# Attention and expert kernel on one core: VectorE makes the low part of the next batch's transposed input one step later

## What was changed

VectorE's subtraction for the low part of `hTk` leaves the end of the third step of a batch and goes into the fourth step, behind `bias(1)` and ahead of `bias(2)`, with its wait for the high part. The operands, the sizes and the number of operations stay as they are, and no other engine's program is edited.

```diff
@@ in VectorE's step @@
-                new = at % NHG == 2 and w_at(at) < B
+                new = at % NHG == 3 and w_at(at) < B
                 par = (w_at(at) + 1) % 2
...
                 bias(0)
                 bias(1)
+                if new:
+                    dve.wait_ge(hTk_high, w + 2)
+                    low(hTk[:, par, LO, :], banks[:, AUX, 0:T], hTk[:, par, HI, :]).then_inc(hT_copied, 1)
                 ln2(at, w, 0)
...
                     last.then_inc(h2_last, 1)
-                if new:
-                    dve.wait_ge(hTk_high, w + 2)
-                    low(hTk[:, par, LO, :], banks[:, AUX, 0:T], hTk[:, par, HI, :]).then_inc(hT_copied, 1)
                 if at == STEPS - 1:
```

## What the kernel has to compute

```python
h = _layernorm(x, axis=-1) * (1 + ca) + sa          # x: (8, 256, 128)
q = jnp.einsum('btc,hcd->bhtd', h, Wq)
k = jnp.einsum('btc,hcd->bhtd', h, Wk)
v = jnp.einsum('btc,hcd->bhtd', h, Wv)
scores = jnp.einsum('bhtd,bhsd->bhts', q, k) * scale + bias[None]
scores = jnp.where(causal[None, None], scores, -jnp.inf)
w = jax.nn.softmax(scores, axis=-1)
out = jnp.einsum('bhts,bhsd->bhtd', w, v)
x = x + ga * (out.transpose(0, 2, 1, 3).reshape(8, 256, 1024) @ Wp + bp)
...
```

## Baseline

| | |
|---|---|
| time, median of 3 runs | 438.27 us (437.82 to 438.34) |
| the profiled execution's own time | 436.78 us |
| its span | 435.0 us |
| granted TensorE clock, mean | 0.931 |
| TensorE busy | 361.8 us (83%) |
| VectorE busy | 336.9 us (77%) |
| ScalarE busy | 280.9 us (65%) |
| GpSimd busy | 199.6 us (46%) |
| VectorE's share of the chain that ended last | 15% |

### Profiler output for the unedited kernel

One profiled execution on the slowest core, in us unless ns is written; L12 is line 12 of the kernel. 1 busy time (PEld: TensorE's weight loads), 2 busy tenths in 40 slices (PEclk: granted clock), 3 DMA queues, 4 the chain that ended last, 5 costly groups with the idle time before them and its releaser, 6 DMA issues.

```text
span 435.0 us, 8053 instructions
## 1 busy us (share of the span) xinstructions
PE 361.8 (83%) x2552; PEld 316.5 (73%) x2552; DVE 336.9 (77%) x1301; ACT 280.9 (65%) x850; POOL 199.6 (46%) x216
## 2 busy tenths in 40 slices
PE   2478999999999999999999999999856758999200
PEld 0366889998999899899899999988755634887100
DVE  3868798899989989989989989986777684343167
ACT  1338878887898898798888888887420042564103
POOL 4037687754445435444364364265230017777500
PEclk9969999999999999999999999999979859999755
DMA  9996000000000000000000000000089303360053
GB/s 189 272 348 123 0 2 2 1 2 2 1 2 1 2 2 1 2 1 2 0 2 2 0 2 2 0 2 1 3 195 326 62 2 43 49 32 31 0 193 97
DMA packets 35226, 21.74 MB, mean 50 GB/s; under 512 B 16584, under 2 KB 32344, under 8 KB 35056
## 3 DMA queue, kind: packets, MB, share of 16 engines
q1 hardware_dynamic: 31888, 18.32, 15.9%
q0 software_dynamic: 1280, 1.67, 3.7%
q10 hardware_dynamic: 2016, 1.25, 1.0%
HBM read 16.64 MB, written 5.57 MB: 51 GB/s over the span
## 4 chain that ended last, share of the span: by engine, by line
PE 63%; DVE 15%; ACT 6%; DMA 6%; issue 4%; POOL 3%; SPq 2%; POOLq 0%; ACTq 0%; DVEq 0%
PE banks L823 15%; PE banks L825 14%; PE banks L824 14%; PE banks L864 8%; PE banks L1064 4%; DMA mod<-mod_dram 2%; ACT S L644 2%; DVE kT L1236 2%; PE banks L998 2%; DVE S L1231 2%; DMA y_got<-ye_dram 1%; SPq L422 1%; POOL S L540 1%; ACT pT L657 1%; DMA xe_sb<-h_dram,token_of 1%
## 5 line engine op out<-in xcount | busy, mean ns | idle before, releaser
L540 POOL TENSOR_TENSOR S<-S,rowinv 128x512 f32<-128x512 f32 x64 | 94.0, 1469 | 123.3 <-DVE rowinv L1258 123.2
L644 ACT ACTIVATE S<-S,rowmin 128x128 f32<-128x128 f32 (+1 forms) x256 | 113.6, 447 | 34.2 <-DVE rowmin L1231 34.2
L1231 DVE CUSTOM_DVE_ANT_0 S<-banks,bias_sb 128x128 f32<-128x128 f32 (+1 forms) x256 | 76.0, 353 | 14.3 <-PE banks L825 14.2
L1236 DVE TENSOR_TENSOR pT<-banks,pT 128x512 fp32r<-128x512 f32 x96 | 65.7, 684 | 5.8 <-ACT pT L657 5.3
L864 PE MATMUL banks<-ident,S 128*128 128x128 f32 x384 | 57.7, 273 | 3.6 <-DVE pT L1236 2.7
L657 ACT ACTIVATE pT<-banks 128x512 fp32r<-128x512 f32 x96 | 56.2, 585 | 1.4 <-PE banks L864 1.4
L644 ACT ACTIVATION_READ_ACCUMULATOR S<-S,rowmin 128x1 f32 x256 | 48.9, 191 | 0.0
L687 ACT ACTIVATE kT<-banks 128x512 fp32r<-128x512 f32 x64 | 37.2, 597 | 16.5 <-PE banks L825 13.9
L864 PEld LDWEIGHTS banks<-ident,S 128*128 128x128 f32 x384 | 44.0, 139 | 5.1 <-DVE pT L1236 3.7
L1236 DVE TENSOR_TENSOR kT<-banks,kT 128x512 fp32r<-128x512 f32 x64 | 42.5, 685 | 4.8 <-ACT kT L687 3.6
L1236 DVE TENSOR_TENSOR u_r<-banks,u_r 128x512 fp32r<-128x512 f32 x64 | 43.4, 679 | 3.1 <-ACT u_r L669 3.1
(11 more groups left out here) (275 smaller groups left out, 859.5 us busy)
## 6 DMA issues: line engine op xcount, KB each, us to landing
mod<-mod_dram SPq DMA_DIRECT2D x1, 2304.0 KB, 10.6
bias_sb<-band_dram SPq DMA_DIRECT2D x1, 2048.0 KB, 10.3
y_got<-in_L_ffn_W_dram SPq DMA_DIRECT2D x1, 2048.0 KB, 13.7
ye_dram<-zeros SPq DMA_DIRECT2D x1, 1024.0 KB, 13.2
h_dram<-hn SPq DMA_DIRECT2D x1, 1024.0 KB, 7.1
ye_dram<-hn SPq DMA_DIRECT2D x1, 1024.0 KB, 9.0
y_got<-ye_dram ACTq DMA_DIRECT2D x2, 512.0 KB, 6.0
xr<-in_L_attn_x_dram SPq DMA_DIRECT2D x1, 896.0 KB, 8.5
```

Of the source, the lines that this page charges most:

```text
L540: t_(part, part, rowinv[:, r, HG * k:HG * k + HG].unsqueeze(2) .to_broadcast([P, HG, hi - lo]), op=ALU.mult).then_inc(normed, 1)
L644: nc.scalar.activation(part, part, ACT.Exp, scale=-1.0, bias=rowmin[:, r, k:k + 1], accum_out=rowsum[:, r, k:k + 1]).then_inc(expd, 1)
L1231: v.tensor_tensor_reduce(out=dst, in0=src, in1=row, scale=-1.0, scalar=3e38, op0=ALU.add, op1=ALU.min, accum_out=rowmin[:, r, col:col + 1] ...
L1236: return v.tensor_tensor(dst, src, high.bitcast(f32), op=ALU.subtract)
```

## Timing with the edit

Faster: a run takes 0.58% less time than it did.

| | before | after |
|---|---|---|
| time, median of 6 runs each | 437.93 us (437.78 to 438.34) | 435.54 us (434.93 to 436.94) |
| ratio, 95% interval | 1 | 0.9942 (0.9926 to 0.9959) |
| span of the profiled execution | 435.0 us | 433.2 us |
| that execution's own time | 436.78 us | 434.93 us |
| TensorE busy | 361.8 us | 359.8 us |

The kernel is faster. The ratio is worth 0.0058 x 437.93 = 2.5 us, with an interval of 1.8 to 3.2 us; the two profiled executions differ by 1.85 us in their own times. The profiled execution of the kernel after is the fastest of its six runs, and that of the kernel before (436.78 us) was 1.0 us faster than the fastest of the six beside it.

What follows compares the result with a forecast made beforehand. The prediction took TensorE to bound the attention, with few bubbles. Six to seven steps at 0.3 us, taken as 1.9 us, off 438.3 us gave 436.4 us, range 435.4 to 437.9 us.

Steps and rivals of the forecast that it cites:

- The size of the operation: Subtraction ahead of the first score group: holds VectorE 0.34 us, not the listed 0.42 us, so that group finishes 0.34 us earlier.
- the 0.38 us bubble: TensorE's weight load idle before the third score group, at the end of a batch's third step; nearly all of it goes.
- The payback in VectorE's idle time: Between second and third score groups, VectorE's 0.29 us idle absorbs the subtraction; third group starts some 0.25 us earlier.
- The prediction's rival: VectorE limits from third score group to fourth step's end; 0.2 us lost per step, about 439.9 us; chance of slower 0.05.
- The count of steps: Of eight moves, six to seven steps gain 0.3 us each; the first two batches have less to gain.
- the sum, 438.3 - 1.9 = 436.4 us: Whole kernel: base time 438.3 us less the 1.9 us gain from the moved subtractions gives the forecast time.
- the term: Total gain of the moved subtractions over the kernel: 1.8 to 2.1 us, taken as 1.9 us.

## Review

### Why the prediction was right in its mechanism, and where its sum was short

**The main cause is the time that the subtraction held VectorE ahead of the first score group.** TensorE's third score group goes into the bank that the first group's four VectorE operations must have read, and they stood behind the subtraction. With the subtraction out of their way the last of the four starts 0.28 us earlier, TensorE starts the third group 0.46 us after the transposes ahead of it instead of 0.74 us, and a batch takes 33.86 us instead of 34.14 us. Up to this matmul the batches of the two kernels agree to 0.01 us. The third group needs the whole bank: the Trainium skill, "PSUM — Partial Sum Buffer", section "PSUM: the matmul accumulator", says that one matmul's output takes at most one bank, 512 float32 columns, and the trace agrees, since each of these matmuls is listed with 512 columns.

**That this path had no slack is shown by adding to it.** With the subtraction made twice in its old place five batches took 172.37 us instead of 170.68 us: 0.34 us more each, with the time of the whole 0.72% up.

**The size of the operation was nearly right.** The prediction counted 0.34 us, the distance to the next operation's start, and not the 0.42 us listed, and said that the first group would be done 0.34 us earlier. Adding a subtraction did cost 0.34 us, but taking it away gave 0.28 us. The first operation of the group now starts 0.12 us after the start of the two-column operation ahead of it (106.98 to 107.10 us), where the subtraction had started after 0.08 us (107.30 to 107.38 us), and the starts of its four operations are spread over 0.64 us instead of 0.62 us. The Trainium skill, "Perfetto Trace Analysis", section "Per-instruction lifecycle: what the profiler-reported window actually captures", says that a VectorE bar ends with the acknowledged write while the next operation may begin to fetch before it. The trace of the kernel before agrees: a bar of 0.42 us from 107.38 us, and the next bar at 107.72 us.

**"Nearly all of the 0.38 us bubble goes" was a little too much.** The spacing fell to 0.46 us, and 0.35 us is what stands there without a wait. The first group's last operation ran from 107.74 to 108.02 us and TensorE started at 108.08 us, 0.06 us behind it (before: 108.62 and 108.69 us), so it still waits for VectorE by 0.11 us a batch, a wait that the list of waits does not show. It is not the subtraction: with two columns of it in the new place a batch took 33.85 us.

**The payback in VectorE's idle time came as said.** VectorE's 0.29 us of idle time before the third score group went, the group started soon after the low part (109.09 us after 108.64 us), and nothing came later on TensorE. The order within the two groups does not matter: with the low part between the first and the second group the batch was 33.85 us. The idle time does matter: with the low part behind the third group the bubble went as well (0.47 us), but VectorE was late with its later work, TensorE lost 0.06 us and 0.08 us at two places further on, and a batch took 34.00 us, so half of the gain was given back. That TensorE's two losses come from VectorE is inferred from their place. The prediction's rival, that VectorE might become the limit over the rest of the step, was the right fear for that place, and wrong for the one that the change chose.

**The count of steps was right, and part of its agreement with the traces is luck.** The prediction took six to seven steps at 0.3 us, 1.9 us in all. Six steps gave 0.28 us each by the spacing, the first, which has less in VectorE's queue, 0.18 us, and the second none (its spacing was 0.35 us already): 6 x 0.28 + 0.18 = 1.86 us. The two profiled executions differ by 1.85 us, but not by these eight steps alone. Of the 1.85 us, 0.12 us arose ahead of the first moved subtraction (the first transposes of a next input stand at 34.34 us before and 34.22 us after), and from the third score group of the last of the eight steps to the end the kernel after took 0.12 us more (length 155.66 us before, 155.78 us after; the other columns are busy times of PE, PEld, DVE, ACT and POOL, the granted clock, DMA share and GB/s):

```profile
279.37:435.03 155.66, 103.73 (x809) 84.85 (x809) 94.90 (x363) 61.54 (x154) 61.44 (x61) 0.84 0.32 72
```

```profile
277.40:433.18 155.78, 102.55 (x811) 84.34 (x809) 95.03 (x364) 61.53 (x154) 61.35 (x61) 0.84 0.32 72
```

**The step that failed is the sum, 438.3 - 1.9 = 436.4 us.** It took the eight steps for the whole difference between timed runs, put everything outside them at nothing, and took its base from three runs. The timed runs show 2.5 us by the ratio (1.8 to 3.2 us) where the term is 1.9 us, and the six runs of before have a median of 437.93 us where the base is 438.3 us. The measured ratio times 437.93 us gives 435.39 us, just below the low end of the range of 435.4 to 437.9 us; the median of the kernel after is 435.54 us.

By the traces, the 0.6 us that the term lacks lie outside the eight steps. The profiled execution of the kernel before took 436.78 us, which is 1.15 us below the median of its timed runs; that of the kernel after took 434.93 us, 0.61 us below its median. So the two traces compare one of the best executions of each kernel, and the usual execution of the kernel before loses 0.54 us more against its best. In the experiments the times go with TensorE's granted clock: 19 executions of the kernel before had mean granted clocks of 0.922 to 0.941 with a median of 0.925; the two at 0.940 and 0.941 took 437.50 and 437.12 us, the other seventeen 438.07 to 441.15 us. Ten executions of the two kernels with a batch of 33.85 us (the low part between the first and second group, and two columns of it) had a median clock of 0.932 and took 434.85 to 437.10 us. So the shorter batches go with a higher clock there. That they cause it is not shown, and the clocks of the six executions beside the kernel after are not on record, so the cause of the missing 0.6 us stays open.

### What to carry to other kernels

Where a queue feeds two consumers, look for the operation whose result nobody reads soon but which stands ahead of one that releases the busiest engine's bank; move it behind the releasing operation, into idle time of its own engine. Count what it holds its engine for (start to next start) as the most that the move can give (here 0.28 us of 0.34 us came), and test the path by doubling the operation in place: if the period grows by exactly its length, it is all on the path. Put it no later than that idle time: a place after it gave back half.

### What the runs showed that was not expected

- The same work takes different times from trace to trace. The stretch from the third score group of the last of the eight steps to the end holds the same work of TensorE in all six kernels; it took 155.66 us before, 155.78 us after, and 156.04 us with two columns of the low part, all at a mean granted clock of 0.84, but 156.99 us with the low part behind the third group, 157.02 us with the subtraction made twice and 157.58 us with the low part behind the first group, all at 0.82. (These clocks are means over both levels, 1.2 and 2.4 GHz.) The differences of up to 1.9 us are nearly as much as the whole gain.
- The kernel before took 437.78 to 438.34 us in the six runs beside the kernel after, and 437.12 to 441.15 us in the 19 runs of the experiments, while the kernels with the shorter batch had nearly the same medians in both (435.54, 435.42 and 435.42 us). The ratios of the experiments (0.9911 and 0.9917) are worth 3.9 and 3.6 us, more than eight batches of 0.27 us account for; the length of a batch is the steadier measure.
- With the subtraction made twice the kernel was 3.2 us slower (2.1 to 4.2 us), where eight times 0.34 us is 2.7 us. The interval holds both. Its trace has a lower clock at 41 to 52 us (0.84), which the kernel before has not (1.00).
